# Attention on one core: fp32 probability tiles multiplied in two column halves of TensorE

### What does this kernel compute?

```python
qkv = hidden_states @ w_attn + b_attn          # 2048 x 1024 -> 2048 x 3072
scores = jnp.einsum('bqhd,bkhd->bhqk', q, k) * SCALE
scores = jnp.where(causal, scores + bias, -jnp.inf)     # alibi bias
attn = jax.nn.softmax(scores, axis=-1)
out = jnp.einsum('bhqk,bkhd->bqhd', attn, v).reshape(B, S, HIDDEN)
return out @ w_proj + b_proj
```

### Which lines change?

The probabilities are no longer split: ScalarE takes one exponential per slot, into fp32 `pt` (20 buffers in place of 10), and `pt_h`, `pt_l` and the subtractions on VectorE and GpSimd are gone. All v tiles are fp32 with 33 columns in place of 98, so `phase_qkv` writes v once instead of in three parts. All products with v are fp32 by fp32; those of even key tiles go to partitions 0 to 32 of `p_o`, those of odd ones to partitions 64 to 96, two slots (one even, one odd) per call in pieces of 256 columns, four slots behind the scores. `ot` has 97 rows instead of 65, is copied in two parts and turned with 97 columns; the two halves are added where the high and low halves were.

```diff
-    LAG = 6
-    SOON = 1
-    RAW = 10
-    RING = 9
-    LOWS = 9
+    LAG = 4
+    BATCH = 2
+    PIECE = 256
+    RAW = 20
...
@@ phase_qkv, ScalarE and VectorE
-                        act.activation(v_out[k % 2][:, :, :, 1:1 + HD].rearrange("p a t d -> p t a d"), turned, ACT.Copy).then_inc(v_high, 1)
-                        act.activation(wide(v_out[k % 2][:, :, :, VS + 1:VC]).rearrange("p a t d -> p t a d"), turned, ACT.Copy
-                                       ).then_inc(v_full, 1)
+                        act.activation(v_out[k % 2][:, :, :, 1:VC].rearrange("p a t d -> p t a d"), turned, ACT.Copy).then_inc(v_full, 1)
...
-                dve.tensor_tensor(v_out[k % 2][:, :, :, 1 + HD:VS].rearrange("p a t d -> p t a d"),
-                                  p_vt[k % 2][:].rearrange("p t (a d) -> p t a d", a=P // HD),
-                                  wide(v_out[k % 2][:, :, :, 1:1 + HD].rearrange("p a t d -> p t a d")), ALU.subtract).then_inc(v_ready, 1)
@@ attention, GpSimd and VectorE (both had this subtraction)
-                pool.tensor_tensor(pt_l[plan.ring(s, plan.LOWS)][:, c:], pt[s % plan.RAW][:, c:], wide(pt_h[r][:, c:]),
-                                   ALU.subtract).then_inc(low_p, 1)
@@ attention, ScalarE
                 act.activation(pt[s % plan.RAW][:, c:], p_t[s % 2][:, c:], ACT.Exp).then_inc(exp_done, 1)
-                if plan.split[s]:
-                    ...
-                    act.activation(pt_h[r][:, c:], p_t[s % 2][:, c:], ACT.Exp).then_inc(high_made, 1)
...
-                act.activation(ot[u % 2][:], p_o[u % 2][0:VS, :], ACT.Copy).then_inc(ot_copied, 1)
+                for at in (0, ODD):
+                    act.activation(ot[u % 2][at:at + VC, :], p_o[u % 2][at:at + VC, :], ACT.Copy).then_inc(ot_copied, 1)
@@ attention, TensorE
-                if plan.split[s]:
-                    r = plan.ring(s)
-                    high_ready(pe, h, s)
-                    pe.matmul(p_o[u % 2][0:VS, c:], vs[b][:, k, 0:VS], pt_h[r][:, c:], start=first, stop=False)
-                    low_ready(pe, h, s)
-                    last = pe.matmul(p_o[u % 2][0:VS, c:], vs[b][:, k, 0:VS], pt_l[plan.ring(s, plan.LOWS)][:, c:], start=False, stop=final)
-                else:
-                    after(pe, exp_done, N * h + s + 1)
-                    last = pe.matmul(p_o[u % 2][0:1 + HD, c:], wide(vs[b][:, k, VS:VC]), pt[s % plan.RAW][:, c:], start=False, stop=final)
-                last.then_inc(pv_done, 1)
+                after(pe, exp_done, N * h + at + plan.BATCH)
+                for e in range(at, at + plan.BATCH, 2):
+                    if plan.slots[e][2] == 0 and g == 0:
+                        pe.matmul(p_o[u % 2][ODD:ODD + VC, 0:P], vs[b][:, 0, :], none[:], start=True, stop=False)
+                    for p0 in range(0, HALF, plan.PIECE):
+                        for s in (e, e + 1):
+                            k = plan.slots[s][2]
+                            c = masked_columns(g, k)
+                            lo, hi = max(p0, c), p0 + plan.PIECE
+                            if lo >= hi:
+                                continue
+                            first = k < 2 and lo == c and not (g == 0 and k == 1)
+                            to = ODD * (k % 2)
+                            last = pe.matmul(p_o[u % 2][to:to + VC, lo:hi], vs[b][:, k, :], pt[s % plan.RAW][:, lo:hi], start=first,
+                                             stop=(k >= QG * g + QG - 2 and hi == HALF))
+                            if hi == HALF:
+                                last.then_inc(pv_done, 1)
```

More of the change, by code:

```diff
@@ L27 @@
 HD = D // H
-VS = 2 * HD + 1
-VC = VS + HD + 1
+VC = HD + 1
+ODD = 64
 QG = 4
@@ L370, in phase_qkv @@
         y_l = [sb(f"y_l{k}", [P, HALF], F32R) for k in range(NB)]
-        v_out = [sb(f"v_out{k}", [P, P // HD, TB, VC], F32R) for k in range(2)]
+        v_out = [sb(f"v_out{k}", [P, P // HD, TB, VC]) for k in range(2)]
         rows_raw = sb("rows_raw", [P, HALF])
@@ L391, in phase_qkv @@
         v_ones = sem("v_ones")
-        v_high = sem("v_high")
-        v_ready = sem("v_ready")
         v_full = sem("v_full")
@@ L430, in store @@
                     else:
-                        sp.wait_ge(v_ready, NB * i + k + 1)
+                        sp.wait_ge(v_ones, 2)
                         sp.wait_ge(v_full, NB * i + k + 1)
                         sp.dma_start(a["v_dram"][bass.ds(P // HD * i, P // HD), :, TB * k:TB * k + TB, :].rearrange("a p t d -> p a (t d)"),
-                                     wide(v_out[k % 2][:]).rearrange("p a t d -> p a (t d)")).then_inc(v_stored[k % 2], 16)
+                                     v_out[k % 2][:].rearrange("p a t d -> p a (t d)")).then_inc(v_stored[k % 2], 16)
             staggered(sp, KT, lambda i, b: None, store)
@@ L479, in _ @@
             for k in range(2):
-                for one in (0, VS):
-                    dve.memset(wide(v_out[k][:, :, :, one:one + 1]), 1.0).then_inc(v_ones, 1)
-            dve.wait_ge(v_ones, 4)
+                dve.memset(v_out[k][:, :, :, 0:1], 1.0).then_inc(v_ones, 1)
             dve.wait_ge(rows_in, 32)
@@ L486, in _ @@
             dve.wait_ge(bias_in, 16)
-            def low_v(i, k):
-                dve.wait_ge(v_high, NB * i + k + 1)
-                dve.wait_ge(v_full, NB * i + k + 1)
-                dve.tensor_tensor(v_out[k % 2][:, :, :, 1 + HD:VS].rearrange("p a t d -> p t a d"),
-                                  p_vt[k % 2][:].rearrange("p t (a d) -> p t a d", a=P // HD),
-                                  wide(v_out[k % 2][:, :, :, 1:1 + HD].rearrange("p a t d -> p t a d")), ALU.subtract).then_inc(v_ready, 1)
             def weights(i, b):
@@ L515, in results @@
                         dve.tensor_tensor(y_l[k][:], y[k % 2][:], wide(y_h[k][:]), ALU.subtract).then_inc(y_split, 1)
[L516 to L519, removed]
             staggered(dve, KT, weights, results)
@@ L525, in turn_v @@
                 pe.wait_ge(y_biased, NB * (3 * i + 2) + k + 1)
-                after(pe, v_ready, NB * i + k - 1)
                 after(pe, v_full, NB * i + k - 1)
@@ L582, in __init__, with batch @@
         assert max(t for t, _ in self.items) < n
-        self.split = [i not in (1, 12, 19, 26) for i in range(n)]
-        assert sum(self.split) % self.RING == 0 and sum(self.split) % self.LOWS == 0
-        self.low = [None if not x else "P" if i in (3, 8, 11, 14, 18, 23, 24, 27, 29, 31, 32, 33, 37) else "D" for i, x in enumerate(self.split)]
+        assert n % self.BATCH == 0 and self.LAG % self.BATCH == 0 and self.BATCH % 2 == 0
+        assert all((x + 1) % self.BATCH == 0 for x in self.ends)
+    def batch(self, s):
+        return self.LAG + self.BATCH - 1 if (s + 1) % self.BATCH == 0 else None
     def pieces(self, u):
@@ L595, in width @@
         return P * (QG * self.groups[x[1]] + x[2] + 1)
[L597 to L605, removed]
     def present(self, h):
@@ L654, in phase_attention @@
     NI = len(plan.items)
-    NS = sum(plan.split)
     assert NI % 2 == 0 and N % plan.RAW == 0 and N % 2 == 0 and NG % 2 == 0 and len(plan.ahead) % 2 == 0
@@ L659, in phase_attention @@
     KR = ROWS + 4
-    OC = 80
+    OC = P
+    OR = ODD + VC
     HQ = NT // 2
@@ L670, in phase_attention @@
         ks = [sb(f"ks{b}", [P, T], F32R) for b in range(3)]
-        vs = [sb(f"vs{b}", [P, NT, VC], F32R) for b in range(3)]
+        vs = [sb(f"vs{b}", [P, NT, VC]) for b in range(3)]
         top = sb("top", [P, NT, 2])
@@ L676, in phase_attention @@
         pt = [sb(f"pt{k}", [P, HALF]) for k in range(plan.RAW)]
-        pt_h = [sb(f"pt_h{k}", [P, HALF], F32R) for k in range(plan.RING)]
-        pt_l = [sb(f"pt_l{k}", [P, HALF], F32R) for k in range(plan.LOWS)]
-        ot = [sb(f"ot{k}", [VS, HALF]) for k in range(2)]
+        none = sb("none", [P, P])
+        ot = [sb(f"ot{k}", [OR, HALF]) for k in range(2)]
         share = sb("share", [P, QG])
-        osum = sb("osum", [P, QG, HD])
+        osum = sb("osum", [P, QG, VC])
         p_s = [ps(f"p_s{k}", [P, CHUNK]) for k in range(2)]
@@ L700, in phase_attention @@
         exp_done = sem("exp_done")
-        high_made = sem("high_made")
-        low_p = sem("low_p")
-        low_d = sem("low_d")
         pv_done = sem("pv_done")
@@ L713, in heads @@
                 body(h, h % 3)
[L715 to L722, removed]
-            if plan.split[s]:
-                high_ready(eng, h, s)
-            else:
-                after(eng, exp_done, N * h + s + 1)
         def exists(h):
@@ L749, in load @@
                              a["rows_dram"][bass.ds(h * 4, 4), :].unsqueeze(1).to_broadcast([4, NG, HALF])).then_inc(stack_in[b], 48)
-                sp.dma_start(wide(vs[b][:]).rearrange("p t d -> p (t d)"),
+                sp.dma_start(vs[b][:].rearrange("p t d -> p (t d)"),
                              a["v_dram"][bass.ds(h, 1)].rearrange("a p t d -> (a p) (t d)")).then_inc(v_in[b], 48)
@@ L782, in _ @@
```

(71 more changed lines are left out.)

### What did one profiled run look like?

The page is one execution under the profiler, slowest core; times in us unless marked ns, Lnnn a source line. Parts: engine busy times, 40 slices in busy tenths (PEclk is TensorE's granted clock), DMA queues, the critical chain, the costliest instruction groups (busy, mean ns, idle before and its releaser), DMA issues. The chain is left out here.

```text
span 2579.7 us, 36280 instructions
## 1 busy us (share of the span) xinstructions
PE 2422.9 (94%) x11776; PEld 1699.6 (66%) x11776; DVE 1671.8 (65%) x2946; ACT 1353.1 (52%) x2944; POOL 666.9 (26%) x593
## 2 busy tenths in 40 slices
PE   6789999999959999999999999999999989988999
PEld 5677777787725556555565556555565558867887
DVE  6833222222248888898988888898988843445444
ACT  2211111111118888888888888888888851011000
POOL 5300000000003333334343333334343332221111
PEclk9999999999959999999999999999999989989999
DMA  5543333333362223131313223131313021121001
GB/s 163 172 136 124 124 127 112 109 127 111 108 151 51 56 59 69 46 76 39 76 40 75 55 60 68 47 76 39 76 39 76 2 98 41 49 86 46 33 33 41
DMA packets 70140, 200.83 MB, mean 78 GB/s; under 512 B 10460, under 2 KB 27868, under 8 KB 63708
## 3 DMA queue, kind: packets, MB, share of 16 engines
q1 hardware_dynamic: 62952, 174.90, 24.2%
q0 software_dynamic: 7040, 24.12, 3.1%
HBM read 122.15 MB, written 76.32 MB: 77 GB/s over the span
## 5 line engine op out<-in xcount | busy, mean ns | idle before, releaser
L812 DVE TENSOR_REDUCE top<-p_s 128x1 f32<-128x1024 f32 (+7 forms) x768 | 692.7, 911 | 147.2 <-PE p_s L981 81.5
L922 ACT ACTIVATE pt<-p_t 128x512 f32<-128x512 f32 (+3 forms) x1280 | 692.3, 541 | 169.0 <-PE p_t L1028 83.5
L792 POOL TENSOR_TENSOR pt_l<-pt,pt_h 128x512 fp32r<-128x512 f32 (+3 forms) x416 | 494.1, 1197 | 875.1 <-ACT pt_h L927 824.9
L927 ACT ACTIVATE pt_h<-p_t 128x512 fp32r<-128x512 f32 (+3 forms) x1152 | 625.7, 543 | 0.0
L1025 PE MATMUL p_t<-qs,ks 100*128 100x512 f32 (+3 forms) x1280 | 545.9, 427 | 24.6 <-ACT pt_h L927 23.4
L872 DVE TENSOR_TENSOR pt_l<-pt,pt_h 128x512 fp32r<-128x512 f32 (+3 forms) x736 | 454.4, 628 | 16.9 <-ACT pt_h L927 14.7
L1045 PE MATMUL p_o<-pt_h,vs 128*65 128x512 f32 (+3 forms) x1152 | 428.8, 372 | 0.0
L978 PE MATMUL p_s<-ks,qs 100*128 100x512 f32 (+3 forms) x1280 | 400.0, 385 | 30.2 <-DMA qs<-rows_scratch 24.4
L1047 PE MATMUL p_o<-pt_l,vs 128*65 128x512 f32 (+3 forms) x1152 | 414.0, 360 | 0.0
L1025 PEld LDWEIGHTS p_t<-qs,ks 100*128 100x128 f32 x1280 | 247.4, 193 | 174.8 <-ACT pt_h L927 116.1
L99 PE MATMUL p_y<-xh,wq_h 128*128 128x512 f32 x768 | 307.3, 400 | 28.5 <-DVE y L511 18.6
(11 more groups left out here) (158 smaller groups left out, 3018.5 us busy)
## 6 DMA issues: line engine op xcount, KB each, us to landing
v_scratch<-v_out SPq DMA_DIRECT2D x32, 784.0 KB, 3.6
vs<-v_scratch SPq DMA_DIRECT2D x32, 784.0 KB
qs<-qh_scratch SPq DMA_DIRECT2D x64, 256.0 KB
ks<-kh_scratch SPq DMA_DIRECT2D x64, 256.0 KB
wq_raw<-in_w_qkv POOLq DMA_DIRECT2D x24, 512.0 KB, 4.3
h_scratch<-w_row SPq DMA_DIRECT2D x16, 512.0 KB, 3.9
qh_scratch<-y_h SPq DMA_DIRECT2D x32, 256.0 KB, 2.8
ql_scratch<-y_l SPq DMA_DIRECT2D x32, 256.0 KB, 3.3
```

The lines of the kernel that those rows point to most:

```text
L792: pool.tensor_tensor(pt_l[plan.ring(s, plan.LOWS)][:, c:], pt[s % plan.RAW][:, c:], wide(pt_h[r][:, c:]), ALU.subtract).then_inc(low_p, 1)
L812: dve.tensor_reduce(top[:, t, c // CHUNK:c // CHUNK + 1], p_s[buf][:, 0:width], AX_X, ALU.max).then_inc(item_used, 1)
L922: act.activation(pt[s % plan.RAW][:, c:], p_t[s % 2][:, c:], ACT.Exp).then_inc(exp_done, 1)
L927: act.activation(pt_h[r][:, c:], p_t[s % 2][:, c:], ACT.Exp).then_inc(high_made, 1)
```

### How long did it take before?

| what | value |
|---|---|
| time, median of 3 runs (lowest to highest) | 2582.6 us (2581.14 to 2591.78) |
| the profiled execution: its own time, its span | 2581.38 us, 2579.7 us |
| TensorE matmul busy | 2422.9 us (94%), 11776 instructions |
| VectorE busy | 1671.8 us (65%) |
| ScalarE busy | 1353.1 us (52%) |
| GpSimd busy | 666.9 us (26%) |
| mean granted TensorE clock | 0.971 |

### What did the forecast say?

TensorE was taken to bound the attention, with 37 us of work a head. Products and wider turning add 8 us a head, less 4 us of waits: +130 us; q/k/v may give back 10 us. Sum about 2700 us, range 2500 to 2900.

### Faster or slower?

The kernel now needs 0.6% more time.

The changed kernel takes 2597.96 us (median of 12 runs, 2596.08 to 2602.21) against 2582.93 us of the kernel before in the same sessions: ratio 1.006, 95% interval 1.005 to 1.0069. It is slower by 15 us. The forecast was +117 us, with a range from 2500 to 2900 us. The profiled execution took 2597.84 us, with a span of 2596.2 us.

The account below looks back on a forecast made before the run.

Parts of the forecast that it names:

- TensorE bounds the attention, and freeing the other engines is worth only the waits: Attention: TensorE has 37 us of work a head; 4 of some 5 us of waits go as ScalarE and VectorE are freed.
- The halves overlap, but in order, so that a full pair takes five steps of 0.21 us: Products with v: second record of one runs beside the first of the other; four pieces take five steps, 1.07 us.
- The fifth step: Products with v: in-order overlap makes four pieces of a full pair take five steps, at 0.21 us a record.
- Some 0.3 us a pair for the way in and out and small costs: Products with v: these costs bring a full pair from 1.07 us to 1.37 us.
- A short pair: Products with v: a short diagonal pair takes 0.8 us, with 4 of them a head.
- 17.7 us a head for its products: Attention before the change: products with v cost 17.7 us a head (36 split slots, 4 unsplit), against 25.1 us after.
- The full overlap as the strongest way to the other side, near 2460 us with hidden switching: Products with v: a pair costs no more than now, waits still go, 4 us a head; faster by over 0.5%: 0.27.
- The q/k/v stage gives back 10 us: The q/k/v stage before the attention: it may give back 10 us.

### Why the prediction had the direction and missed the size

The measured outcome is a small loss made of two larger shifts: the attention grew by 50 us, the q/k/v stage with the gap behind it shrank by 36 us, and the rest moved by 2 us. The main cause of the loss is that TensorE, which bounded the attention before, got hardly less work in the products themselves, and 16 more stretches of 33-column products a head, each with 0.33 to 0.36 us of cost at its edges (the ordinary matmul ahead is held 0.14 us too long, the last products 0.09 us, the ordinary matmul behind 0.10 us). Four fp32r products of 512 columns (two split slots) held it for about 0.94 us before; the four fp32 products of a full pair on two column halves hold it for 0.99 us. Per head the edges went from 1.4 us (4 stretches) to 6.6 us (20), 5.2 us more; waits for ScalarE and VectorE fell from 4.9 to 2.0 us, 2.9 us less; products without their edges went from about 17.1 to 16.1 us, and turning 97 rows instead of 65 added 0.3 us. That is +1.8 us, from 41.46 to 43.23 us a head. With each pair's products parted into two calls, so that a head has 36 stretches, a head took 49.17 us, 5.94 us more with the same columns, and the kernel 2808.65 us; 190 of those 211 us are this cost, most of the others a first head at a low clock. So the edges do set the time.

Point by point:

- *TensorE bounds the attention, and freeing the other engines is worth only the waits.* Right. ScalarE fell from 86% to 59% busy and VectorE from 88% to 59%, and 2.9 of 4.9 us of waits a head went, where 4 of 5 were forecast. This term was too hopeful by about 1 us a head and hid part of the next miss.
- *The halves overlap, but in order, so that a full pair takes five steps of 0.21 us.* Wrong, and the step that failed. The trace shows four steps of 0.216 us, in twos 7 ns apart, 0.99 us a full pair, 1.23 us with what the matmuls around it are held, instead of 1.37 us. With the issue order swapped, so that in-order starts would need seven steps, the time stayed (2599.76 us); with pieces of 512 columns it stayed too (2595.06 us). Each half runs through its own products. The fifth step was 16 x 0.216 = 3.5 us a head, about 110 us, in a forecast that came out 102 us too high. With most products on one half alone the kernel took 2933.22 us, so their overlap is worth some 335 us. The Trainium skill, "TensorE: Matmul & The Clock Gate", Part 3 (The mechanism), calls matmuls strictly FIFO in start and end. The starts of this case's fp32 products on different column halves were not (at 1205.655 us a later product's first record started ahead of the second record, at 1205.784 us, of the one issued before it), and the measurement decides.
- *Some 0.3 us a pair for the way in and out and small costs.* Nearly right, and the term that carries the loss: a full pair measured 0.99 us plus 0.24 us on the matmuls around it, 1.23 us where 1.37 was forecast, of which 0.36 us lie beyond its four steps. A short pair measured 0.79 us, where 0.8 was forecast. The cost of the kernel before was put too low, as 17.7 us a head for its products against 18.5 with their edges. So the products rose by 4.3 us a head, where 7.4 were forecast. The Trainium skill, "TensorEngine Tiling (Array Packing)", Key Properties, says that a change of tiling mode drains TensorE. The trace fits that, with 0.09 to 0.17 us ahead of the stretch, 0.09 us at its end and 0.10 us of bare weight load behind it. It doesn't prove it: the 33-column products are also the only ones that run as two fp32 records each, and no run parts the width from the type. Two halves are not needed for it, since with most products on one half the edges were the same.
- *The full overlap as the strongest way to the other side, near 2460 us with hidden switching.* Half of it came true: the overlap was full, the switching was not hidden, and the two together, with the waits, give the small loss.
- *The q/k/v stage gives back 10 us.* Mis-sized: 36 us. With VectorE's subtraction put back alone the kernel took 2620.53 us, and the stretch of q/k/v products grew from 536.6 to 563.9 us, against 566.3 us in the kernel before. The subtraction waited for ScalarE's copy at the head of VectorE's queue, the next bias addition stood behind it and TensorE behind that. The trace before shows 18.6 us of TensorE's waits for VectorE ahead of these products, more than the sum forecast. The rest is clock: the stage's mean granted clock went from 0.98 to 1.00 of the 2.4 GHz level when the waits went. Of the 30 us that the products' stretch lost in all, some 19 us are idle time and some 11 us clock. Another 6 us went in the gap behind the stretch and did not come back with the subtraction.

### What carries over to other kernels?

Fp32 products of 33 columns on different column halves of TensorE ran fully side by side here, in whichever of the tried orders they were issued, but each stretch of such work among ordinary matmuls has a price at its edges (0.33 to 0.36 us here), so that the number of stretches counts as much as the work in them. Fewer and longer stretches are no free remedy: with four slots a call the edges fell by 3.1 us a head and the waits rose by 7.6 us, and the kernel took 2730.02 us, as TensorE then waited for exponentials (probably since two score buffers could not keep ScalarE fed, which no run shows). And before crediting a change with a freed engine, ask which engine's records are already back to back; here that engine kept its load, and the surprise lay in another stage, where a small operation that waited had stood at the head of a queue.

### What did the runs show of the hardware?

The two column halves took up products out of their issue order: with all four records of the even tile issued ahead, the odd tile's first record started 13 ns after the even one's (1200.114 and 1200.127). An fp32 product of 256 columns runs as two records of 0.216 us each, and in full pairs TensorE started the two halves' records in twos, 2 to 14 ns apart. The first ordinary matmul behind a stretch has its weight load right at its own start, not ahead of it (1204.20 and 1204.21 in the kernel with four slots a call), and it holds TensorE for 0.34 us instead of 0.23. In the q/k/v stage of the kernel before, the slices of 25 us in which TensorE idled some 2.7 us had a mean granted clock of 0.93; without the idle time they had 1.00.
